# A recurrent layer with its mixing network on scaled weights, its last two turns merged, and its mixes dealt over the row blocks

**Profiler page.** One profiled execution on the slowest core, in us unless ns is written; L12 is line 12 of the kernel. 1 busy time (PEld: TensorE's weight loads), 2 busy tenths in 40 slices (PEclk: granted clock), 3 DMA queues, 4 the chain that ended last, 5 costly groups with the idle time before them and its releaser, 6 DMA issues. The chain is left out here.

```text
span 697.3 us, 11409 instructions
## 1 busy us (share of the span) xinstructions
PE 551.0 (79%) x3728; PEld 291.0 (42%) x3728; DVE 529.8 (76%) x1050; ACT 339.6 (49%) x648; POOL 305.3 (44%) x355
## 2 busy tenths in 40 slices
PE   2489998999888989878687697978898888975634
PEld 1223333333333323333254364645665555653423
DVE  6677998899887884476237899998989999888621
ACT  4114887888876878532232244434444352423222
POOL 4344456545653102233027464755565564553110
PEclk9999999999998999999779999999999999988766
DMA  7755657785658736471217636244352616171000
GB/s 221 222 132 127 155 149 185 202 183 156 185 159 200 198 99 184 126 199 55 62 24 128 95 58 104 64 75 94 49 120 41 112 14 108 33 120 31 0 15 15
DMA packets 97114, 78.44 MB, mean 112 GB/s; under 512 B 11521, under 2 KB 91937, under 8 KB 97057
## 3 DMA queue, kind: packets, MB, share of 16 engines
q1 hardware_dynamic: 92576, 71.44, 44.8%
q10 hardware_dynamic: 4480, 6.29, 3.3%
HBM read 31.30 MB, written 29.36 MB: 87 GB/s over the span
## 5 line engine op out<-in xcount | busy, mean ns | idle before, releaser
L282 DVE TENSOR_REDUCE mx<-bank 128x2 f32<-128x512 f32 x256 | 168.3, 684 | 36.3 <-PE bank L154 31.5
L227 ACT ACTIVATE prob<-bank 128x512 f32<-128x512 f32 x256 | 147.4, 603 | 47.4 <-PE bank L161 44.1
L154 PE MATMUL bank<-KS,QS 48*128 48x256 bf16 x512 | 102.2, 296 | 30.0 <-DVE mx L282 10.7
L161 PE MATMUL bank<-QS,KS 50*128 50x256 bf16 x512 | 99.1, 283 | 0.8 <-ACT prob L227 0.6
L176 PE MATMUL bank<-prob,VA 128*32 128x256 f32 x1024 | 85.6, 407 | 0.4 <-ACT prob L227 0.4
L885 POOL TENSOR_TENSOR g_xm<-g_z,g_xa 128x256 f32<-128x256 f32 x80 | 53.8, 698 | 68.7 <-DVE g_z L1248 68.7
L1259 DVE TENSOR_TENSOR_SCAN g_S<-bank,g_a 128x256 f32<-128x256 f32 x128 | 77.5, 665 | 4.0 <-POOL g_a L901 4.0
L154 PEld LDWEIGHTS bank<-KS,QS 48*128 48x128 bf16 x512 | 30.1, 96 | 113.3 <-DVE mx L282 69.9
L901 POOL TENSOR_TENSOR g_a<-g_vbc,g_k 128x1016 f32<-128x1016 f32 x32 | 75.9, 2372 | 0.0
L343 POOL TENSOR_TENSOR parts<-rest,zero 128x512 bf16<-128x512 f32 x16 | 16.7, 1042 | 104.7 <-DVE rest L308 104.7
L1262 DVE TENSOR_TENSOR g_S<-g_S,g_r 128x1024 f32<-128x1024 f32 x32 | 59.5, 1859 | 1.1
(11 more groups left out here) (146 smaller groups left out, 1076.3 us busy)
## 6 DMA issues: line engine op xcount, KB each, us to landing
g_vbc<-g_v SPq DMA_DIRECT2D x128, 128.0 KB, 3.9
raw_scratch<-raw SPq DMA_DIRECT2D x16, 512.0 KB, 3.3
stack_scratch<-parts SPq DMA_DIRECT2D x32, 192.0 KB, 2.9
QS<-stack_scratch SPq DMA_DIRECT2D x32, 192.0 KB, 3.7
KS<-stack_scratch SPq DMA_DIRECT2D x32, 192.0 KB, 4.5
xin<-in_x_ctx ACTq DMA_DIRECT2D x16, 256.0 KB, 3.1
stack_scratch<-parts SPq DMA_DIRECT2D x32, 128.0 KB, 2.8
q_scratch<-qkvT SPq DMA_DIRECT2D x16, 128.0 KB, 3.3
```

Of the source, the lines that this page charges most:

```text
L154: m = nc.tensor.matmul(SM[s % 2][:, a * T:(a + 1) * T], QS[b.slot][rows, 2 * tp + a, qb * 128:(qb + 1) * 128], KS[b.slot][rows, 2 * tp + a ...
L161: m = nc.tensor.matmul(SC[u % 2][:, a * T:(a + 1) * T], KS[cur.slot][rows, 2 * tp + a, kb * 128:(kb + 1) * 128], QS[cur.slot][rows, 2 * tp ...
L227: nc.scalar.activation(prob[u % NPROB][:, :, :].rearrange("p a t -> p (a t)"), SC[u % 2][:, :], ACT.Exp, scale=1.0 / math.sqrt(D0)).then_i ...
L282: nc.vector.tensor_reduce(mx[:, qb, NTILE * hh + 2 * tp:NTILE * hh + 2 * tp + 2], SM[hh][:, :].rearrange("p (a t) -> p a t", a=2), AX_X, A ...
```

**Old kernel.**

| | us |
|---|---|
| profiled execution, time | 700.24 |
| its span | 697.3 |
| VectorE busy, 420 to 450 / 510 to 540 / 570 to 600 us | 27.40 / 27.99 / 27.33 of 30 |
| TensorE busy, the same stretches | 24.08 / 26.73 / 24.15 of 30 |
| VectorE, TensorE busy, 660 to 680 us | 4.24, 8.14 of 20 |
| granted TensorE clock, 450 to 540 / 600 to 620 / 640 to 660 / 660 to 680 us | 0.94 / 0.83 / 0.69 / 0.65 |

**Task.**

```python
xa = _ln(x, ln1_w, ln1_b)
sx = jnp.concatenate([state[:, 1:2] - xa[:, :1], xa[:, :-1] - xa[:, 1:]], axis=1)
xxx = jnp.tanh((xa + sx * maa_x) @ maa_w1).reshape(b, l, 5, DM)      # E=256, 5 x 32 hidden
xxx = jnp.einsum('blfd,fde->blfe', xxx, maa_w2)
xm = xa[:, :, None] + sx[:, :, None] * (maa_stack + xxx)
xk, xw, xv, xr, xg = (xm[:, :, j] for j in range(5))
w = jnp.exp(-jnp.exp(time_decay + jnp.tanh(xw @ td_w1) @ td_w2)).reshape(b, l, h, s_)
r, k, v = ...                                  # xr @ Wr.T, xk @ Wk.T, xv @ Wv.T, in 32 heads of 8
g = jax.nn.silu(xg @ Wg.T)
def step(s, rkvw):                             # a scan over the 128 positions
    a = k_t[..., :, None] * v_t[..., None, :]
    out = jnp.einsum('bhi,bhij->bhj', r_t, u * a + s)
    s = a + w_t[..., :, None] * s
og = ...                                       # out, normalised in each head, * gn_w + gn_b
x1 = x + og * g @ Wo.T
xc = _ln(x1, ln2_w, ln2_b)
sx2 = jnp.concatenate([state[:, 0:1] - xc[:, :1], xc[:, :-1] - xc[:, 1:]], axis=1)
rr = jax.nn.sigmoid((xc + sx2 * ffn_maa_r) @ Wfr.T)
kk = jnp.square(jax.nn.relu((xc + sx2 * ffn_maa_k) @ Wfk.T))
return x1 + rr * (kk @ Wfv.T)
```

**Change tried.** The mixing network no longer gets xa + sx * maa_x as one tile: TensorE adds xa with the weights and sx with weights scaled by maa_x once. In the same way u goes into the head-sum matrix, and the product r * k moves from VectorE to GpSimd, before its key-value multiply 1. Two kinds of mixes are issued alternately, each on its own 32 rows of the array, and released together. Turns 8 and 9 become one list for each engine, in which the t stages of groups 6 (AHEAD) and 7 (LAST) alternate; group 7 has tiles and two banks of its own there, which the earlier stages have left. The stages that turns and the merged list share became functions (centred, variance, gate, ...) with the instructions as they were.

```diff
+@dataclass
+class Output:
...
@@ early_tiles, recurrent
-    mixin = keep("g_mixin", [128, EB, N], F32)
...
-    RB = (T6[:, 0:L1], T7[:, N:N + L1])
+    usual = Output(cent, sq, on, gated, sd, rg, x1, xn2, xa2, sx2, xk, xr, kk, th2, y, T6, T7, 1)
+    final = Output(xm[0][0], xm[1][0], xm[2][0], xm[3][0], z[0][0:GB * H1, 0:L1], z[1][0:GB * H1, 0:L1], ew, xn, xa[0], sx[0],
+                   kT[0], vT[0], rT[0], x_in[0], x_in[1], MIX[0], MIX[1], 0)
+
+    def stage(g):
+
+        return final if isinstance(g.n, int) and g.n == NG - 1 else usual
+
+    def spare(engine, done, count, g):
+
+        if stage(g) is usual:
+            need(engine, s[done], count)
...
-        for c in range(NG - 2, NG + 2):
+        for c in range(NG - 2, stop):
             run(*plan(0, c, True))
...
+    LAST, AHEAD = Pair(0, NG - 1), Pair(0, NG - 2)
...
@@ gpsimd, in a turn
             mixed(8, 10)
-            key_value(1, f)
...
+            if f:
+                need(pool, s["cb"], f.n)
+                pool.wait_ge(s["evac"], f.n * PJ + J_R + 1)
+                nc.gpsimd.tensor_tensor(cols(ruk), cols(rT[f.slot]), cols(kT[f.slot]), ALU.mult).then_inc(s["ruk"], 1)
+            if f:
+                key_value(1, f)
+            if t:
+                output(t)
+
+        def everything():
+            iterations(pool, run)
+            key_value(2, LAST)
+            key_value(3, LAST)
+            gate(AHEAD)
+            deviation(AHEAD)
+            gate(LAST)
+            deviation(LAST)
+            output(AHEAD)
+            output(LAST)
...
@@ tensor, mixing(e, f)
-            pe.wait_ge(s["mixin"], e.n + 1)
+            pe.wait_ge(s["xa"], e.n + 1)
             for eb in range(EB):
-                nc.tensor.matmul(feat(e)[:, 0:N], maa1[:, eb, 0:128], mixin[:, eb, :], start=(eb == 0), stop=(eb == EB - 1))
+                nc.tensor.matmul(bl(feat(e)[:, 0:N]), maa1[:, eb, 0:128], xa[e.slot][:, eb, :, 1:L1 + 1], start=(eb == 0), stop=False)
+            pe.wait_ge(s["sx"], e.n + 1)
             for eb in range(EB):
-                last = nc.tensor.matmul(feat(e)[0:DM, N:2 * N], maa1[:, eb, 128:160], mixin[:, eb, :], start=(eb == 0), stop=(eb == EB - 1))
+                nc.tensor.matmul(feat(e)[:, 0:N], maa1x[:, eb, 0:128], sx[e.slot][:, eb, :], start=False, stop=(eb == EB - 1))
+            for eb in range(EB):
+                nc.tensor.matmul(bl(feat(e)[0:DM, N:2 * N]), maa1[:, eb, 128:160], xa[e.slot][:, eb, :, 1:L1 + 1], start=(eb == 0), stop=False)
+            for eb in range(EB):
+                last = nc.tensor.matmul(feat(e)[0:DM, N:2 * N], maa1x[:, eb, 128:160], sx[e.slot][:, eb, :], start=False, stop=(eb == EB - 1))
             last.then_inc(s["maa"], 1)
...
+        def bonus(m):
+            pe.wait_ge(s["ruk"], m.n + 1)
+            need(pe, s["og"], m.n)
+            for hb in range(EB):
+                last = nc.tensor.matmul(pair(STATE)[:, 0, :], headsum_u[:, hb, :], ruk[:, hb, :], start=(hb == 0), stop=(hb == EB - 1))
+            last.then_inc(s["cb"], 1)
...
+            def mixes(pair_of):
+
+                i0 = MIX_ORDER.index(pair_of[0]) * EB
+                need(pe, s["z"], f.n * NM + i0 + (len(pair_of) - 2) * EB)
+                for eb in range(EB):
+                    for k, mix in enumerate(pair_of):
+                        out = mix_bank(f, i0 + k * EB + eb)
+                        if mix == MIX_G:
+                            last = nc.tensor.matmul(out, maa2b[:, eb * 128:(eb + 1) * 128], th5b[:, :], start=True, stop=True)
+                        else:
+                            r = slice(DM * mix, DM * mix + DM)
+                            last = nc.tensor.matmul(out, maa2[r, eb * 128:(eb + 1) * 128], th5[r, :], start=True, stop=True, tile_position=(DM * mix, 0))
+                last.then_inc(s["xxx"], len(pair_of))
...
-                mixes(MIX_W)
-                mixes(MIX_K)
...
+                mixes((MIX_W, MIX_K))
...
-                mixes(MIX_V)
-                mixes(MIX_R)
...
+                mixes((MIX_V, MIX_R))
...
+        def everything():
+            iterations(pe, run)
+            bonus(LAST)
+            centred(AHEAD)
+            gates(LAST)
+            variance(AHEAD)
+            sums(LAST, 0)
+            sums(LAST, 1)
+            spread(AHEAD)
+            sums(LAST, 2)
+            sums(LAST, 3)
+            centred(LAST)
+            projected(AHEAD)
+            variance(LAST)
+            output_features(AHEAD)
+            spread(LAST)
+            projected(LAST)
+            keys(AHEAD)
+            receptance(AHEAD)
+            output_features(LAST)
+            values(AHEAD)
+            keys(LAST)
+            receptance(LAST)
+            values(LAST)
...
@@ vector, mixing_input(e)
-            dve.wait_ge(s["sx"], e.n + 1)
-            for eb in range(EB):
-                last = nc.vector.scalar_tensor_tensor(bl(mixin[:, eb, :]), bl(sx[e.slot][:, eb, :]), v("maa_x", eb), xa[e.slot][:, eb, :, 1:L1 + 1], ALU.mult, ALU.add)
-            last.then_inc(s["mixin"], 1)
...
@@ vector, in a turn
-                for hb in range(EB):
-                    last = nc.vector.scalar_tensor_tensor(ruk[:, hb, :], rT[f.slot][:, hb, :], v("u", hb), kT[f.slot][:, hb, :], ALU.mult, ALU.mult)
-                last.then_inc(s["ruk"], 1)
...
+        def everything():
+            iterations(dve, run)
+            scan(LAST, 0)
+            bonus(LAST)
+            scan(LAST, 1)
+            inverse(AHEAD)
+            scan(LAST, 2)
+            normalised(AHEAD)
+            gates(LAST)
+            scan(LAST, 3)
+            summed(LAST)
+            residual(AHEAD)
+            inverse(LAST)
+            output_offset(AHEAD)
+            normalised(LAST)
+            shifted(AHEAD)
+            residual(LAST)
+            output_offset(LAST)
+            shifted(LAST)
+            output(AHEAD)
+            output(LAST)
...
@@ program, once before the recurrent layer
+            for eb in range(EB):
+                for dst, src, name in (("g_maa1x", "g_maa1", "maa_x"), ("g_headsum_u", "g_headsum", "u")):
+                    k = VECS.index(name)
+                    nc.vector.tensor_scalar(env[dst][:, eb, :], env[src][:, eb, :], env["g_vec"][:, eb, k:k + 1], None, ALU.mult)
```

More of the change, by code:

```diff
@@ L435 @@
 EARLY = 2
+@dataclass
+class Output:
+    cent: object
+    sq: object
+    on: object
+    gated: object
+    sd: object
+    rg: object
+    x1: object
+    xn2: object
+    xa2: object
+    sx2: object
+    xk: object
+    xr: object
+    kk: object
+    th2: object
+    y: object
+    bank6: object
+    bank7: object
+    norm: int
 class Pair:
@@ L860, in sync @@
         kept(sp, NPAIR)
-        iterations(sp, run)
+        iterations(sp, run, NG + 2)
         for i in range(2):
@@ L876, in scale, with key_value, gate, deviation @@
             rsqrt(e.n, 0, "aggr", "var", "rstd")
+        def key_value(i, m):
+            hb = UN[i][0]
+            if i == 0:
+                pool.wait_ge(s0_ready[m.slot], m.use * 16 + 16)
+                pool.wait_ge(s["evac"], m.n * PJ + J_K + 1)
+            pool.wait_ge(g_vin[i], (m.n + 1) * 16 * JH)
+            need(pool, s["scan"], m.n * NU + i - 1)
+            key = bl(kT[m.slot][:, hb, :])[:, :, 0:L1 - 1].unsqueeze(1).broadcast_to((128, JH, GB, L1 - 1))
+            a4 = aS[i % 2][:, :, :].rearrange("p j (b l) -> p j b l", b=GB)
+            v4 = vbc[i][:, :, :].rearrange("p j (b l) -> p j b l", b=GB)
+            nc.gpsimd.tensor_copy(a4[:, :, :, 0], s0[m.slot][:, hb, UN[i][1] * JH:(UN[i][1] + 1) * JH, :]).then_inc(s["edge2"], 1)
+            nc.gpsimd.tensor_tensor(a4[:, :, :, 1:L1], v4[:, :, :, 0:L1 - 1], key, ALU.mult).then_inc(s["kv"], 1)
+        def gate(t):
+            o = stage(t)
+            pool.wait_ge(s["on2"], t.n + 1)
+            pool.wait_ge(s["gsd"], t.n * EB + EB)
+            spare(pool, "wo", t.n, t)
+            nc.gpsimd.tensor_tensor(cols(o.gated), cols(o.on), cols(gs[t.slot]), ALU.mult).then_inc(s["gated"], 1)
+        def deviation(t):
+            rsqrt(t.n, stage(t).norm, "aggr2", "var3", "rstd2")
+        def output(t):
+            o = stage(t)
+            need(pool, g_out[t.slot], t.use * 16)
+            pool.wait_ge(s["y"], t.n + 1)
+            nc.gpsimd.tensor_tensor(cols(out_t[t.slot]), cols(o.y), cols(o.x1), ALU.add).then_inc(s["fin"], 1)
         def run(x, e, f, m, t):
@@ new lines, in project, with sums @@
+        def project(g, mix, wt, bank, done):
+            pe.wait_ge(s["xm"], g.n * NM + (MIX_ORDER.index(mix) + 1) * EB)
+            for ob in range(EB):
+                for eb in range(EB):
+                    last = nc.tensor.matmul(pair(bank)[:, ob, :], wt[:, eb, ob * 128:(ob + 1) * 128], xm[mix][g.slot][:, eb, :],
+                                            start=(eb == 0), stop=(eb == EB - 1))
+            last.then_inc(s[done], 1)
+        def sums(m, i):
+            hb, jq = UN[i]
+            if i == 0:
+                pe.wait_ge(s["cv"], m.n + 1)
```

(209 more changed lines are left out.)

265 lines of the change are left out of this document (93 added, 172 removed).

**Predicted.** VectorE was taken to set the pace in full turns, and the last group's lone chain the tail. From 701 us, 2 us gained in the turns and 9 in the tail gave 690 us, 681 to 698 us 8 times in 10.

**Effect.** Faster: a run takes 3.5% less time than it did.

The kernel after took 673.62 us (median of four runs, 668.79 to 678.37), against 699.52 us for the kernel before beside it: a ratio of 0.9654 (95% interval 0.9574 to 0.9733). It is faster by 25.9 us, where 11 were forecast. The profiled execution took 676.02 us, its span 674.2 us, 23.1 us shorter than the span before.

The account below looks back on a forecast made before the run.

Parts of the forecast that it names:

- the full turns: Recurrent layer, VectorE setting the pace: 2 us gained over all turns, after about 1 us given back in each.
- the tail: Last group's chain at the end: last four scans through near 648 us, 9 to 10 us sooner; 9 us gained.
- the two instructions of the mixing input: VectorE in each turn: loses two instructions of 483 ns each, which lie on the path.
- the bonus product: VectorE in each turn: loses 2 x 818 ns, but the 1.6 us turn into a longer wait before y.
- The cost on GpSimd: Product of some 1.3 us pushes GpSimd's output onto VectorE's 1.23 us multiply; about 1 us given back each full turn.
- The dealt mixes: Mixing network on TensorE: dealing mixes in turn saves at most 1.1 us a turn, which the path doesn't see.
- The second term: Tail's merged chain: pays some 7 us for the other group's matmuls, regains about as much through higher clock and table load.

**Why the prediction was wrong.**

The forecast was 690 us (681 to 698): 2 us gained in the full turns, 9 us in the tail. The kernel took 673.62 us against 699.52. By the traces the five full turns, 2 to 6, gained 9.6 us and the tail, from turn 8 on, 13.1.

**The main cause that was missed is a collision between VectorE and GpSimd that the change removes by accident.** Two VectorE instructions (xr, the mixed input of the channel mixing's receptance) multiply and add tiles in SBUF, and GpSimd's key-value multiply 0 is due at the same moment. In four of the five full turns GpSimd got in between them, and the second xr lasted some 2.5 us instead of 0.48. Without the two instructions of the mixing input, xr starts about 1 us earlier and ends 0.02 to 0.27 us before that multiply begins. The interval around it, from VectorE's multiply by r behind scan 2 to the one behind scan 3, fell from 10.08 to 7.09 us: 0.93 us for the two instructions (that is what the one turn without a collision gained, 8.02 to 7.09) and 2.07 us for the collision. Over five turns these are 12.9 us, 4.6 of work and 8.3 of waiting. It was shown from both sides: the two instructions put back with their result unread gave the 10.1 us intervals again, and in the kernel before one more wait on GpSimd, behind xr, brought every interval to 8.0 us and the five turns from 188.67 to 179.97 us (0.9897 of the time). The scaled weights alone, without the rest of the change, brought the five turns to 175.87 us, a gain of 12.8; the rest of the change, by its turns the bonus product on GpSimd, took 3.2 of that back, which leaves the 9.6.

The Trainium skill, "SBUF — State Buffer", section "Who interferes with whom", says that a VectorE instruction with two inputs in SBUF contends with a GpSimd instruction that reads SBUF, and that one with at most one SBUF input, outside the 2-port perf modes, doesn't. The same page of the Trainium skill, section "Summary: rules for kernel authors", says that the second one to issue is blocked until the first finishes. The traces agree: xr lasted 2.95 us for the two beside a key-value multiply of 2.57, 0.88 alone, and four scans, which take one input from PSUM, took 2.42 to 2.43 us with and without a key-value multiply beside them.

**The step that failed** was the term for the two instructions of the mixing input, which were taken to be worth what they last, 2 x 483 ns a turn. They were worth 2.6 us a turn (12.9 in five), since what stands behind them came out of the collision. The kernel before had the sign: VectorE's lines give xr a mean of 1257 ns and xk, its twin, 482. The forecast used this very contention for the cost of the bonus product (a multiply by r takes 3.00 us where a GpSimd multiply overlaps it) and didn't look for one that the change might end.

**The bonus product** was judged rightly in what it saves, and not in where it costs. The forecast was that its 1.6 us on VectorE would turn into a longer wait and so gain nothing. The wait before y (VectorE's last step of the channel mixing) went from 0.73 to 2.21 us, and from the multiply behind scan 3 to y it is 5.67 us in both kernels. The cost on GpSimd was forecast as about 1 us in each full turn, by a full collision of GpSimd's output with the multiply behind scan 0. That overlap is only partial (1.70 us for 1.23) and costs 0.2 us a turn against the kernel with the scaled weights alone. The full collision is another one and stands in turn 2: there the product puts key-value multiply 1 onto that multiply, which takes 3.46 us, and the turn is 2.2 us longer. With the product back on VectorE it takes 1.23 us again.

**The dealt mixes** do nothing that can be seen: eight passes took 1.14 us before and 1.13 after, in full turns. With the mixes issued kind by kind the five turns took 180.09 us for 179.06, and lay between 35.2 and 37.1 us as they do with them dealt.

**The tail** was forecast by the right mechanism and too small. The forecast gain was 9 us, and 13.1 were measured from turn 8's mark (the start of the multiply behind its scan 0) to the end. Group 7's head sums were to be complete 9 to 10 us sooner, and were 11.2 us sooner beyond what the turns had gained. The forecast put them at 648 us, 18.5 us after turn 8's mark; they took 16.57. Group 7's scan units follow each other in 4.2 to 4.9 us, and in 6.0 to 10.7 before. As forecast, it is the steps of the group ahead that no longer stand between them: in the longest gap of the kernel before, the key-value multiply began at 643.78 us, right behind GpSimd's step for group 6's norm. A smaller part, 1.4 us, is a collision again: one multiply by r that took 2.61 us before takes 1.22, and now GpSimd is the one that waits (its small copy took 1.18 us for 0.20). The second term, 7 us paid for the other group's matmuls and as much got back, came out 1.8 us better: the last stretch took 38.2 us for 40.0, with TensorE at a mean clock of 0.81 for 0.70 (the eight passes of group 7's keys took 1.99 us where they had taken 3.78) and the table load of the last tanh at 661.45 us, ahead of the last chain's end. How much each of the two gave back was not measured. That the merge brings this is shown by undoing it: 67.81 us from turn 8's mark to the end instead of 54.75.

What stays open is why single turns last some 1.5 us more in several of the kernels: TensorE comes late to the head sums of scan 3 there (VectorE waits 2.1 to 2.4 us for them instead of 0.76), and no run shows what makes it late.

**What to carry to other kernels.**

When a change shortens VectorE's or GpSimd's list, look at what the shift makes meet or miss, not only at the instructions that go: an instruction with a mean far above that of its twin is the place. Before taking work off VectorE, try to hold back the GpSimd instruction that collides: here one wait was worth nearly as much in the full turns (8.7 us) as the whole change (9.6). Work moved off an engine at a point where it waits anyway gains nothing, and costs what it disturbs where it goes.

One collision of this kind is left in the kernel after, as it was before: the multiply by r behind scan 1 lasts 3.00 to 3.02 us in every full turn, with a key-value multiply begun 0.4 us ahead of it, and the one behind scan 3 lasts 1.23 to 1.31 us. By the difference at most some 1.8 us a turn lie there, an estimate; no run tried it.

```profile
486.09 2.34 POOL L930 TENSOR_TENSOR g_a<-g_vbc,g_k 128x1016 f32<-128x1016 f32 x1
486.50 3.01 DVE L1430 TENSOR_TENSOR g_S<-g_S,g_r 128x1024 f32<-128x1024 f32 x1
```

**What was not expected of the hardware.**

- Who wins between two engines can hang on tens of nanoseconds and on how work is cut: GpSimd gets in between two instructions of one VectorE stage. In the kernel before, the same code lost 2.07 us in four turns and nothing in one (8.02 us), where VectorE's second xr came first and GpSimd's copy lasted 0.47 us for 0.20. In that turn the copy had begun 0.06 us after the first xr; in the closest of the other four (578.64 and 578.66 us) it had begun 0.02 us before it. In turn 2 VectorE's multiply behind scan 0 begins 0.10 us after GpSimd's copy both in the kernel after (403.83 and 403.93 us) and with the merge undone (408.99 and 409.09); it took 3.46 us in the one and 1.22 in the other, where GpSimd's key-value multiply took 3.38 us instead.
- It works in both directions: GpSimd's copy of 128x8 elements lasted 1.18 us when VectorE's multiply of 1.22 us had begun just before (619.45 and 619.54 us).
- With the four extra matmuls TensorE has little room left in a full turn: it is busy for 33.53 of 36 us in the stretch of one (547 to 583 us), where it was for 31.59 of 38.
